# Attention scores as 32x32 tiles on the diagonal of TensorE's array

### What does this kernel compute?

```python
q = prelu(bn(conv1x1(feature, q_w)))          # 256 -> 32 channels; k and val likewise
qr = q.transpose(0, 3, 2, 1).reshape(B * W, H, IC)      # one 160 x 32 matrix per image column
kr = k.transpose(0, 3, 1, 2).reshape(B * W, IC, H)
att = softmax(matmul(qr, kr), axis=-1)        # 160 x 160 per column
for w, d in ((d1_w, 1), (d2_w, 3), (d3_w, 5)):          # three dilated 3x3 convolutions of val
    t = relu(bn(dconv(val, w, d)))
    branches.append(matmul(att, t.transpose(0, 3, 1, 2).reshape(B * W, H, IC)))
res = concatenate(branches, axis=0).reshape(B, W, H, 3 * IC).transpose(0, 3, 2, 1)
out = prelu(bn(conv1x1(res, o_w)) + feature)  # 96 -> 256 channels
```

### What was edited?

The stationary operand becomes a plain copy of the queries times a sign (`qcol`, 128 x 5 x 32) instead of the masked block diagonal (`qdiag`, 128 x 5 x 128). Each full-array matmul of the scores becomes four, one per group, that read partitions 32g to 32g+31 and write the same partitions of the scores' PSUM bank. The mask `signed_quarter`, its four fills and one constant go; `signed` is one column. One semaphore increment is put between two waits on TensorE.

```diff
@@ -78,7 +78,7 @@
         rbuf = sb("rbuf", [128, KT * R * W])
         win = sb("win", [128, 2, ND * R * WP])
         vbuf = sb("vbuf", [128, 2, WP])
-        qdiag = sb("qdiag", [128, 2, NQ, 128])
+        qcol = sb("qcol", [128, 2, NQ, IC])
         kcol = sb("kcol", [128, 2, H])
         tcol = sb("tcol", [128, 2, NHB, NV])
         tfirst = sb("tfirst", [128, 2, G, NV])
@@ -89,7 +89,7 @@
         wconv = sb("wconv", [128, ND, 3, IC])
         wout = sb("wout", [NB + 1, C])
         ident = sb("ident", [128, 128])
-        signed_quarter = sb("signed_quarter", [128, G])
+        signed = sb("signed", [128, 1])
         nmax = sb("nmax", [128, 2, NQ])
         rden = sb("rden", [128, 2, NQ])
         alphas = sb("alphas", [128, 4])
@@ -198,7 +198,7 @@
         last_z_out = [sem(f"last_z_out{m}") for m in range(RING)]
 
         PAD_DMAS = 2 * (B * IC // 128)
-        CONSTS = 10 + G
+        CONSTS = 9
         SETUP_STEPS = 15 + KT + 5 + 4 * ND + 2
         FIRST = NQ - 1
 
@@ -347,14 +347,11 @@
                 ins.then_inc(consts, 1)
                 pool.wait_ge(consts, done[0])
 
-            for t in (ident[:, :], signed_quarter[:, :], win[96:128, :, :], wconv[96:128], vbuf[:, :, :],
+            for t in (ident[:, :], win[96:128, :, :], wconv[96:128], vbuf[:, :, :],
                       probT[:, :, NQ:2 * NQ]):
                 const(pool.memset(t, 0.0))
             const(pool.affine_select(out=ident[:, :], in_=ident[:, :], compare_op=ALU.not_equal, fill=1.0,
                                      base=0, pattern=[[-1, 128]], channel_multiplier=1))
-            for g in range(G):
-                const(pool.memset(signed_quarter[IC * g:IC * g + IC, g:g + 1], 1.0))
-
             const(pool.memset(win[96:97, :, :], 1.0))
 
             for t in (tcol, tfirst):
@@ -371,10 +368,9 @@
                 pool.tensor_copy(kcol[:, m, NA * IC:].unsqueeze(2), keys[:, :, NA:NHB]).then_inc(qk_staged, 1)
 
                 pool.tensor_tensor(
-                    qdiag[:, m].rearrange("c q (g p) -> c q g p", g=G),
-                    q_img[:, bass.ds(u, 1), :].rearrange("c o (p q) -> c (o q) p", q=NQ).unsqueeze(2)
-                    .to_broadcast([128, NQ, G, IC]),
-                    signed_quarter[:, :].unsqueeze(1).unsqueeze(3).to_broadcast([128, NQ, G, IC]),
+                    qcol[:, m],
+                    q_img[:, bass.ds(u, 1), :].rearrange("c o (p q) -> c (o q) p", q=NQ),
+                    signed[:, :].unsqueeze(2).to_broadcast([128, NQ, IC]),
                     ALU.mult).then_inc(qk_staged, 1)
 
             def stage_t(b, u, i, m):
@@ -458,8 +454,11 @@
                 for n, qs in enumerate((range(SQ), range(SQ, NQ))):
 
                     pe.wait_ge(exp_done, U * NQ + (SQ, NQ)[n])
+                    pe.sem_inc(waited, 1)
                     for a, q in enumerate(qs):
-                        mm = pe.matmul(s_ps[n][:, H * a:H * a + H], qdiag[:, m, q, :], kcol[:, m, :], start=True, stop=True)
+                        for g in range(G):
+                            part = slice(IC * g, IC * g + IC)
+                            mm = pe.matmul(s_ps[n][part, H * a:H * a + H], qcol[part, m, q], kcol[part, m, :], start=True, stop=True)
                     mm.then_inc(s_done, 1)
 
             def turn_prob(U, m):
@@ -611,7 +610,7 @@
                 step(dve.tensor_tensor(w, w, pscale[:, 0:3 * IC], ALU.mult))
             for n in range(3):
                 step(dve.tensor_scalar(wqkv[:, :, n, :], wqkv[:, :, n, :], sign[:, n:n + 1], None, ALU.mult))
-            step(dve.tensor_scalar(signed_quarter[:, :], signed_quarter[:, :], sign[:, 0:1], sign[:, 1:2], ALU.mult, ALU.mult))
+            step(dve.tensor_tensor(signed[:, :], sign[:, 0:1], sign[:, 1:2], ALU.mult))
             v_rows = wconv[0:3 * IC].rearrange("p d k o -> p (d k o)")
             step(dve.tensor_scalar(v_rows, v_rows, sign[0:3 * IC, 2:3], None, ALU.mult))
             for d in range(ND):
```

### What does the profiler show before the change?

How to read it: one execution, slowest core, us unless ns; L and a number is a source line. 1 busy time by engine, 2 the same in 40 slices (tenths; PEclk the granted TensorE clock), 3 DMA queues, 4 the chain that set the end, 5 groups by cost and what they waited for, 6 DMA issues and landing times.

```text
span 5033.7 us, 175705 instructions
## 1 busy us (share of the span) xinstructions
PE 4268.1 (85%) x64320; PEld 3325.5 (66%) x64320; DVE 2545.8 (51%) x5076; ACT 1885.4 (37%) x4165; POOL 1039.2 (21%) x1619
## 2 busy tenths in 40 slices
PE   5789779977997799877997789977999779988777
PEld 4677567766776677666776667766676667765555
DVE  3246225521552177522774247722577217767777
ACT  2233223332332254333543334423444324434444
POOL 0044004400530044201441024400343004410000
PEclk9999999999999999999999999999999999988888
DMA  8933893398239877797777977789677987779999
GB/s 222 244 95 82 230 246 80 90 239 232 75 99 255 218 235 242 226 260 206 241 246 230 258 210 242 245 235 253 209 243 226 258 226 239 244 237 349 357 347 334
DMA packets 781392, 1132.84 MB, mean 225 GB/s; under 512 B 227200, under 2 KB 442848, under 8 KB 781280
## 3 DMA queue, kind: packets, MB, share of 16 engines
q1 hardware_dynamic: 525280, 814.85, 58.0%
q10 hardware_dynamic: 256000, 316.25, 18.7%
HBM read 749.99 MB, written 317.95 MB: 212 GB/s over the span
## 4 chain that ended last, share of the span: by engine, by line
PE 59%; DMA 29%; SPq 4%; DVE 3%; issue 3%; ACT 1%; ACTq 1%; POOL 0%; DVEq 0%; POOLq 0%
DMA win<-v_padded 12%; PE ps L487 11%; DMA v_padded<-vbuf 10%; PE ps L462 10%; PE ps L489 10%; PE pr_banks L512 9%; PE ps L437 5%; DMA xbuf<-x 3%; SPq L248 3%; PE pr_banks L501 3%; DMA out<-t_img 3%; PE ps L470 3%; PE pr_banks L570 3%; PE ps L421 2%; PE pr_banks L437 2%
## 5 line engine op out<-in xcount | busy, mean ns | idle before, releaser
L823 ACT ACTIVATE prob<-ps,nmax 128x160 f32<-128x160 f32 x1600 | 527.0, 396 | 720.0 <-DVE nmax L653 720.0
L487 PE MATMUL ps<-tcol,probT 128*128 128x97 f32 x3200 | 721.0, 307 | 18.9 <-DVE obuf L673 12.9
L634 DVE SCALAR_TENSOR_TENSOR q_img<-ps,colbias,prob 128x160 f32 x320 | 159.4, 498 | 1052.4 <-ACT prob L770 1052.4
L487 PEld LDWEIGHTS ps<-tcol,probT 128*128 128x128 f32 x3200 | 486.6, 190 | 260.2 <-issue 74.5
L437 PE MATMUL ps<-win,wconv 128*32 128x160 f32 x11520 | 456.9, 312 | 229.4 <-DMA win<-v_padded 226.4
L437 PE MATMUL pr_banks<-win,wconv 128*32 128x160 f32 x11520 | 448.7, 309 | 199.6 <-DMA win<-v_padded 199.5
L370 POOL COPY kcol<-k_img 128x128 f32 (+1 forms) x320 | 94.9, 297 | 2523.8 <-ACT t_img L783 2172.2
L489 PE MATMUL ps<-tfirst,probT 128*32 128x97 f32 x12800 | 605.0, 261 | 0.0
L770 ACT ACTIVATE prob<-ps,leakbias,alphas 128x160 f32<-128x160 f32 x960 | 395.3, 481 | 545.2 <-PE ps L425 541.9
L437 PEld LDWEIGHTS ps<-win,wconv 128*32 128x32 f32 x11520 | 388.6, 113 | 296.2 <-issue 280.5
L421 PE MATMUL ps<-xbuf,wqkv 128*32 128x160 f32 x10240 | 434.9, 311 | 164.9 <-DMA xbuf<-x 111.9
(11 more groups left out here) (75 smaller groups left out, 4958.5 us busy)
## 6 DMA issues: line engine op xcount, KB each, us to landing
xbuf<-x SPq DMA_DIRECT2D x520, 640.0 KB, 7.0
win<-v_padded SPq DMA_DIRECT2D x960, 255.0 KB, 4.8
out<-zbuf ACTq DMA_DIRECT2D x200, 640.0 KB, 4.1
attended<-obuf ACTq DMA_DIRECT2D x960, 80.0 KB
t_img<-x SPq DMA_DIRECT2D x120, 640.0 KB, 8.7
out<-t_img ACTq DMA_DIRECT2D x120, 640.0 KB, 7.6
tfirst<-tcol SPq DMA_DIRECT2D x1280, 48.0 KB, 2.6
win<-attended SPq DMA_DIRECT2D x200, 240.0 KB, 3.9
```

Source lines behind the costliest of these rows:

```text
L487: pe.matmul(pv_ps[:, cols], probT[:, m, NQ + q, :], tcol[:, m, NHB - 1, :], start=True, stop=False)
L823: act.activation(prob[:, m, q], s_ps[n][:, H * a:H * a + H], ACT.Exp, bias=nmax[:, m, q:q + 1]).then_inc(exp_done, 1)
```

### What were the times without the change?

| | before |
|---|---|
| median of 3 runs | 5008.7 us (5003.0 to 5031.22) |
| span of the profiled execution | 5033.7 us |
| TensorE matmul busy | 4268.1 us (85%) |
| TensorE weight load busy | 3325.5 us (66%) |
| VectorE, ScalarE, GpSimd busy | 2545.8, 1885.4, 1039.2 us |
| step of the column phase, without projection | 5.39 us (405.55 to 410.94) |

### What was predicted before the run?

The prediction took TensorE to bound the kernel in the column phase. From 5008.7 us it added 38 us for changes of tile shape and subtracted 10 us for GpSimd's shorter copy: 5037 us, range 4960 to 5095.

### Did it help?

Change in run time: +1.4%.

| | before | after |
|---|---|---|
| median | 5016.19 us (5003.0 to 5031.22) | 5091.89 us (5080.7 to 5093.59) |
| span of the profiled execution | 5033.7 us | 5090.1 us |
| step without projection, scores to scores | 5.39 us | 5.48 us |
| two steps with projection | 16.43 us | 16.99 us |
| GpSimd busy | 1039.2 us | 694.5 us |

The changed kernel is slower: ratio 1.0144, 95% interval 1.011 to 1.0178, which is 55 to 89 us of 5016. A fourth run of the kernel before was taken, so its median differs a little from the one shown at the start.

A forecast was written before the change was run, and what follows sets the result against it.

The forecast's parts named there:

- TensorE bounds the column phase, so GpSimd's gain mostly does not reach the end: Column phase: TensorE waits for GpSimd's masked copy only 8 times, once an image; saving 1.2 us each gains 10 us.
- The packing is neutral: Scores on TensorE: forty 32x32 tiles at the convolution's 36.8 ns each take 1.47 us, against 1.46 us today.
- far rival: Scores: tiles writing one PSUM bank run in turn, 4.4 us a step more, some 6400 us; chance 4%.
- A passage between tile shapes costs time: TensorE's order around the scores: each change of tile shape costs 0.11 us, because neighbours overlap less there.
- The size of the passages: One more in 120 steps without projection, two in 200 with it: 520 x 0.11 = 57 us, taken as 38.
- may hide: At the head of the scores, the shorter weight load may hide a third of the 57 us, leaving 38 us.
- The strongest way to the other side: Scores: diagonal tiles' weight loads hide wholly and shape changes are cheap, saving 42 us, with GpSimd's 10: 4957 us.

### Why was the prediction nearly right?

The prediction said 5037 us, in a range of 4960 to 5095: slower by 28 us than the 5008.7 us before. The change took 5091.89 us, 76 us or 1.44% more than the 5016.19 us of the kernel before with its fourth run, and 3 us below the top of the range. The direction and the mechanism were right; the size of one term was off, 38 us for the changes of shape where the steps show 66, and it took the width of the range to hold the time. The main cause of the loss is the change of tile shape on TensorE, 0.28 us in each of 200 steps and 0.08 us in each of 120, 66 us in all.

**TensorE bounds the column phase, so GpSimd's gain mostly does not reach the end: right.** GpSimd's copy of the queries fell from 1.61 to 0.54 us, and its busy time by 345 us. What reached TensorE is the start of eight column phases: its waits there are 25.8 us with all scores tiled from the masked copy and 17.3 us with the short copy. The prediction counted 10 us for it. The total times of these two kernels, 5097.21 and 5091.89 us, do not separate.

**The packing is neutral: right.** It was forecast from the convolution, which runs column tiles of 160 columns at 36.8 ns a tile. Forty 32x32 matmuls last 1.56 us from the first start to the last end in a step with projection, and so did ten full ones. The prediction's far rival, that tiles writing one PSUM bank run in turn, would have made 4.4 us more of each step; the four diagonal tiles write one bank at full pace. The Trainium skill (TensorEngine Tiling (Array Packing), Gotcha 1) says that different row tiles cannot access the same bank at the same time; the measured 1.56 us differs, at least for tiles that write different partitions, and the measurement decides.

**A passage between tile shapes costs time: right, and it is the main cause of the loss.** Replacing one of the five matmuls of each score step by four 32x32 tiles made the kernel 104 us slower, no less than the whole change, since it too adds two passages to a step and does so in all 320. Each step without projection grew by 0.33 us. With forty tiles in both kernels and the scores right behind attend, which ends on 128x32 tiles, a step was 0.13 us shorter with 128x32 tiles than with 32x32 ones (5.34 and 5.47 us). Taking away the passages in attend, by making its full-array matmuls column tiles too, made the kernel 209 us faster although its matmuls rose from 50 to 80 records a step. The Trainium skill (TensorEngine Tiling (Array Packing), Key Properties) says that changing the tiling mode drains the engine. The traces agree in so far as the time is lost there: with tiles behind tiles of the same shape the next group starts after 0.19 us, with another shape after 0.31 us.

**The size of the passages: the term that was off.** The prediction set 0.11 us for each passage from the overlap that is lost, one more in a step without projection and two in a step with it, 57 us in all. It then took a third off because the short weight load at the head "may hide" it, 38 us, or 0.07 us a passage. Without projection that held: the one added passage costs 0.08 us net. There the second full-array matmul had started 0.24 us behind the first, and the second four tiles start 0.16 us behind the first four, so the head is shorter and pays part of what the tiles' end costs. With projection the scores followed on other full-array work in the kernel before, with the second matmul 0.18 us behind the first, so hardly anything could be saved there. The two passages cost 0.28 us a step, and not 0.15: 0.09 before the scores, 0.09 behind them, and 0.10 inside the projection that follows, whose first weight load can no longer run ahead. That last part had been left out.

The sum is 200 x 0.28 + 120 x 0.08 = 66 us, less 8 for GpSimd: 58 us, against 56.4 us by which the profiled spans differ and 60 us by which the time from the first to the last scores of the eight column phases grew in the traces (2201.5 to 2261.5 us), and inside the measured interval of 55 to 89 us, near its lower end. By the medians the loss is 76 us; the 18 us beyond 58 are not attributed. The kernel before alone had medians of 5016, 5034 and 5021 us in three sets of runs, a spread as large as that rest.

**The strongest way to the other side did not come.** It wanted the forty tiles to run faster than the ten and the passages to be cheap, for 4957 us, which is just outside the stated range. The tiles gained no time over the scores as a whole, and the passages were not cheap.

### What carries over to other kernels?

Count the passages between tile shapes in TensorE's instruction order, not the tiles: a pair cost 0.28 to 0.33 us in the scores here, and a group of one shape among others pays for both its edges. If a product is to be tiled, put it beside others of the same shape, or tile its neighbours too: with attend all on one shape the kernel took 4811.8 us instead of 5020.9. Look first whether a new order takes away work that hid another engine's wait: with attend moved to stand right before the scores the kernel took 5494 us instead of 5034, because TensorE then waited up to 1.7 us for VectorE in nearly every step with projection. A masked copy on an engine that is off the path is cheap; taking 345 us of it away returned about 8 us of TensorE's waits, and the time does not show it.

### What was not expected of the hardware?

A passage also slows the first operation behind it: the first half of the projection, not edited, went from 1.08 to 1.18 us from start to start. Its first weight load began 0.29 us before the scores' last recorded end in the kernel before, and in the changed kernel only 0.25 us after their last load, at the same time as the first matmul that needs it. And attend on one tile shape took 0.33 us for each q where it took 0.70 with two shapes, so more than half of that product's time lay in its passages and in what goes with the full-array form; how much is which was not separated.
